# Second attention's logits from one stacked matmul per head pair, half a step at a time, with a new order of pieces on four queues

## The chip, the cores and the metric

The kernel runs on one core of a Trainium2 chip. The metric is the device time of one execution in microseconds (us); lower is better. The core has five engines with a queue each, which run on their own and wait for one another on semaphores: TensorE (PE in the profile; its weight loads are PEld), VectorE (DVE), ScalarE (ACT), GpSimd (POOL) and SyncE (SP), which here only issues DMAs.

## What is computed

Four residual layers over 32 sequences ("batches") of 256 tokens of width 256, with a context of 77 rows for each sequence. The third layer is the one that changes:

```python
qp = jnp.einsum('bld,ed->ble', q, Wq)
scores = jnp.einsum('bld,bmd->blm', qp, kv)
idx = jnp.argmax(scores, axis=-1)
mem = jnp.take_along_axis(kv, idx[..., None], axis=1)
mkv = jnp.einsum('bld,ed->ble', mem, Wkv)
mk, mv = jnp.split(mkv, 2, axis=-1)
logits = jnp.einsum('bhld,bmd->bhlm', qh, mk) * scale
attn = jax.nn.softmax(logits, axis=-1)
out = jnp.einsum('bhlm,bmd->bhld', attn, mv)
```

It has 16 heads of width 16. Layers one and two are a ReLU attention and a feed-forward network with three +1/-1 matrices (widths 1024, 1024, 256). Layer four is a gated feed-forward network that all tokens share plus 64 experts, of which each token takes eight, at most 128 tokens an expert.

## The kernel before

There are two phases. The first goes through the 32 batches as a software pipeline that is written out by hand for each engine: one pass of `body(n)`, which is `first(n)` and then `second(n)`, works on four batches at once: layer one of batch n+1 (`a_` pieces), layer two of batch n (`b_`), layer three of batch n-1 (`c_`) and the shared part of layer four with the routing of batch n-2 (`d_`). Each engine's `first` and `second` list the same pieces in an order of its own; nothing else decides the order. GpSimd has one `body`, in which the scatters of routed rows to a table in DRAM (groups a to k, 16 indirect DMAs a batch) are paced by other engines' semaphores; group j waits until the first logits of its pass are there. The second phase runs the experts and is the same in both kernels, but for where two scratch tiles lie.

Products that must be nearly fp32 are made of fp16 parts: a high part (`_h`) that ScalarE or GpSimd writes and a low part (`_l`, the rest) that VectorE or GpSimd writes.

Layer three of a batch in `first`: `c_qp` projects the queries (feature-major, `qp_h` and `qp_l`), `c_am` and `c_argmax` pick the context row of each token, `c_cnt` and `c_counts` count how often each context row is picked. The softmax then runs over context rows weighted by their count, with rows of count 0 shut out by a large negative number. The 16 heads are two chunks of 8 (HC), the 256 tokens two tiles, so there are four steps r. A step is:

- `c_lg(r)`: logits of 128 tokens by 8 heads by 77 rows in `ps_lg`, two PSUM banks with 4 heads (308 columns) each. Each bank gets four fp16 products: the mask row, high by high, low key by high query, high key by low query. The keys (`kb_h`, `kb_l`, made by GpSimd's `take_keys`) are laid out in blocks so that 64 rows of the array serve a bank.
- `c_max(r)` on VectorE: one maximum over both banks. `c_exp(r)` on ScalarE: eight exponentials, one a head, into `p32`.
- `c_pt(2r)`, `c_pt(2r+1)`: TensorE turns the five 128-column blocks of `p32` (three, then two), ScalarE takes the high part, VectorE the low part.
- `c_av(r)`: TensorE multiplies by the counted values; `c_norm(r)` on VectorE divides.

`c_lg(r)` waits until step r-1's exponentials have left `ps_lg`. TensorE fills these waits with `b_l1(m)`, eighths of the middle product of layer two (16 matmuls of 256 columns each).

For layer one of batch n+1, GpSimd's `ln_norm` writes the normalised rows as `xh` (high and low), and SyncE's `turn_x` turns them by a transposing DMA into `xt0`, which `a_q(n+1)`, the first piece of TensorE's `second`, waits for. SyncE issues in order: store of finished rows (`store_x4`), passing of routed rows to the scatter's buffer (`pass_rows`), `turn_x`, the loads. On VectorE `ln_first(n+1)` makes the statistics that `ln_norm` starts from.

Of the kernel before, what the change touches and what calls it, by code (L numbers as in the profile page):

```python
# [8 lines left out]
F16 = mybir.dt.float16  # L9
# [16 lines left out]
HB = HC // 2  # L26
VW = DH + 1
# [8 lines left out]
NEG = -1e30  # L36
# [6 lines left out]
TURNED = [range(0, 3), range(3, PC)]  # L43
# [50 lines left out]
def build(nc, x, ctxT, maskT, g_xattn, g_ffn, wq0, wk0, wv0, bq0, bk0, bv0, k0, k1, k2, s0, s1, s2,  # L94
          wqT1, wkvT1, wcT1, gates_w, sgu_w, sdown_w, e_wts, out, table):
    es = ExitStack()
    with es:
# [34 lines left out]
        row0 = sb("row0", [P, P], BF16)  # L132
# [4 lines left out]
        halfmask = sb("halfmask", [P, HB])  # L137
        pad_in = sb("pad_in", [P, 1])
# [73 lines left out]
        kr_h, kr_l = sb("kr_h", [P, S2], F16), sb("kr_l", [P, S2], F16)  # L212
        kb_h, kb_l = sb("kb_h", [P, HB, S2], F16), sb("kb_l", [P, HB, S2], F16)
# [6 lines left out]
        mrow = sb("mrow", [P, HB, S2], BF16)  # L220
# [5 lines left out]
        p32 = sb("p32", [P, PC * P])  # L226
        pt_h, pt_l = sb("pt_h", [P, PC, P], F16), sb("pt_l", [P, PC, P], F16)
# [8 lines left out]
        th = sb("th", [P, IS // P, S])  # L236
        ga = sb("ga", [P, 4, S])
# [28 lines left out]
        eth = [sb(f"eth{i}", [P, P]) for i in range(2)]  # L266
        ega = [sb(f"ega{i}", [P, P]) for i in range(2)]
# [24 lines left out]
        x1_copied = sem("x1_copied")  # L292
# [7 lines left out]
        cx_ok, kr_hi = sem("cx_ok"), sem("kr_hi")  # L300
# [4 lines left out]
        lg_rdy, z_ok, p_ok = (many(n, 4) for n in ("lg_rdy", "z_ok", "p_ok"))  # L305
# [84 lines left out]
        def _(sp):  # L390
# [21 lines left out]
            def pass_rows(b, m=None):  # L412
                if m is not None:
                    sp.wait_ge(tr_hi[0], m + 1)
# [6 lines left out]
            def store_x4(b):  # L421
                sp.wait_ge(x4_ok, b + 1)
                sp.dma_start(out[bass.ds(b * S, S)].rearrange("(t p) n -> p t n", p=P), x4[:, :, :]).then_inc(x4_out, 16)
# [18 lines left out]
            sp.wait_ge(consts2, 31)  # L442
# [83 lines left out]
        def _(pool):  # L526
# [12 lines left out]
            g.affine_select(out=row0[:, :], in_=row0[:, :], compare_op=ALU.not_equal, fill=1.0,  # L539
                            base=0, pattern=[[0, P]], channel_multiplier=1).then_inc(consts2, 1)  # L540

# [4 lines left out]
            pool.wait_ge(consts2, 10)  # L546
            g.affine_select(out=headmask[:, :], in_=headmask[:, :], compare_op=ALU.is_gt, fill=0.0,
                            base=DH, pattern=[[DH, HC]], channel_multiplier=-1).then_inc(consts2, 1)
            g.affine_select(out=row0[:, :], in_=row0[:, :], compare_op=ALU.not_equal, fill=1.0,
                            base=-P // 2, pattern=[[0, P]], channel_multiplier=1).then_inc(consts2, 1)  # L550
            pool.wait_ge(consts2, 12)
            g.tensor_tensor(halfmask[:, :], headmask[:, 0:HB], headmask[:, HB:HC], ALU.add).then_inc(consts2, 1)
            g.iota(iota_k[:, :], pattern=[[1, S2]], base=0, channel_multiplier=0,
# [17 lines left out]
            g.memset(p32[:, HC * S2:PC * P], 0.0).then_inc(consts2, 1)  # L571

            g.memset(pool_pad[:, :], 0.0).then_inc(consts2, 1)
            pool.wait_ge(consts2, 31)
# [23 lines left out]
            def take_keys(b):  # L598
# [4 lines left out]
                w(pool, lg_rdy.sem, lg_rdy.nth(3, b - 1))  # L603
# [5 lines left out]
                g.tensor_tensor(kr_l[:, :], kr32[:, :], kr_h[:, :], ALU.subtract).then_inc(handoff, 1)  # L609
                hm = halfmask[:, :].unsqueeze(2).to_broadcast([P, HB, S2])  # L610
                pool.wait_ge(handoff, b + 1)
                g.tensor_tensor(kb_h[:, :, :], kr_h[:, :].unsqueeze(1).to_broadcast([P, HB, S2]), hm, ALU.mult).then_inc(kb_ok, 1)
                g.tensor_tensor(kb_l[:, :, :], kr_l[:, :].unsqueeze(1).to_broadcast([P, HB, S2]), hm, ALU.mult).then_inc(kb_ok, 1)
# [43 lines left out]
            def ln_norm(b):  # L657
# [3 lines left out]
                w(pool, tr_hi[0], b)  # L661
# [4 lines left out]
                if not early(b):  # L666
# [7 lines left out]
                    g.tensor_tensor(xh[:, 1], xn[0][:, :, :], xh[:, 0], ALU.subtract).then_inc(tr_hi[0], 1)  # L674
# [73 lines left out]
        def _(act):  # L748
# [13 lines left out]
            act.wait_ge(consts2, 31)  # L762
# [62 lines left out]
            def c_exp(r, b):  # L825
                act.wait_ge(z_ok.sem, z_ok.nth(r, b))

                if r:
                    act.wait_ge(pt_rdy.sem, pt_rdy.nth(2 * r - 1, b))
                else:  # L830
                    w(act, pt_rdy.sem, pt_rdy.nth(7, b - 1))
                for h in range(HC):
# [1188 lines left out]
```

## Time and profile before

| | |
|---|---|
| median of 3 runs | 1845.79 us (1844.07 to 1846.68) |
| profiled execution, its own time | 1848.02 us |
| its span in the trace | 1846.1 us |
| TensorE busy, share of span | 91% |
| VectorE, ScalarE, GpSimd busy | 71%, 52%, 55% |

The profile comes from one execution. Its own time is 1.9 us above its span and 2.2 us above the median of the timed runs. A batch pass in the middle takes 47.9 us from one point of the loop to the same point of the next; the passes fill most of the span, and the experts' phase the end. A busy share is an average; what bounds a stretch is seen only in its waits. Rows of a timeline (PE, DVE, ACT, POOL, SPq) give start, length, engine, line, operation, tiles and count; a bracket gives idle time before the row and what ended it. A row of the view by stretches gives the stretch, its length, the busy time and instructions of TensorE, its weight loads, VectorE, ScalarE and GpSimd, the granted clock of TensorE as a share of 2.4 GHz, the DMA engines' busy share and GB/s.

### The profile page before, as it was taken

How to read it: one execution, taken by the hardware profiler on the slowest of the kernel's cores; microseconds unless marked ns; L12 is line 12 of the kernel's file. 1: busy time of each engine (PE TensorE's matmuls, PEld its weight loads, DVE VectorE, ACT ScalarE, POOL GpSimd, SP SyncE). 2: the span in 40 equal slices, each digit the busy share in tenths (PEclk: the TensorE clock that was granted, in tenths of full speed). 3: DMA queues.
4: the chain of work that ended last, by engine and by line, in shares of the span. 5: the costliest groups of instructions: out<-in, count | busy, mean ns of one | idle time of the engine just before them, and what ended most of it. 6: DMA issues, size and time to landing. Idle time of an engine off the chain costs nothing.

```text
span 1846.1 us, 51408 instructions
## 1 busy us (share of the span) xinstructions
PE 1683.3 (91%) x17188; PEld 1418.6 (77%) x17188; DVE 1313.5 (71%) x4610; ACT 965.3 (52%) x2789; POOL 1019.9 (55%) x1627
## 2 busy tenths in 40 slices
PE   5799999999999999999999999999999997558875
PEld 4588888888888888888888888888888876347765
DVE  5477777777777777777777777777777775445554
ACT  3455555555555555555555555555555544224443
POOL 4126555566556666655666655666566554344555
PEclk9899999999999999999999999999999999579998
DMA  7501111111111111111111111111011112138886
GB/s 237 139 23 48 49 46 44 47 45 39 30 31 27 37 26 43 29 27 30 27 30 33 26 26 26 26 27 28 19 28 26 27 57 68 48 111 202 202 195 133
DMA packets 134336, 108.98 MB, mean 59 GB/s; under 512 B 70559, under 2 KB 123753, under 8 KB 134296
## 3 DMA queue, kind: packets, MB, share of 16 engines
q1 hardware_dynamic: 100504, 89.30, 16.9%
q0 software_dynamic: 33792, 19.17, 5.9%
q8 instruction: 22, 0.36, 0.1%
q14 instruction: 18, 0.15, 0.0%
HBM read 51.63 MB, written 111.84 MB: 89 GB/s over the span
## 4 chain that ended last, share of the span: by engine, by line
PE 47%; issue 13%; ACT 11%; DVE 11%; DMA 9%; POOL 8%; POOLq 0%; DVEq 0%; ACTq 0%; SPq 0%
PE bank L1126 13%; PE bank L1024 8%; DMA out<-ey,aid 8%; ACT p L833 6%; POOL table L636 5%; PE ps_lg L1186 4%; PE ps_pt L1201 3%; PE ps_yo L1142 3%; PE ps_yo L1024 3%; PE ps_tr L1050 3%; PE bank L1110 3%; PE ps_m L1024 2%; ACT xr L769 2%; DVE rmax L1675 2%; POOL rs L652 1%
## 5 line engine op out<-in xcount | busy, mean ns | idle before, releaser
L636 POOL DMA_INDIRECT table<-xs,slot x496 | 504.4, 1017 | 201.4 <-issue 171.3
L833 ACT ACTIVATE p<-ps_lg,rmax 128x77 f32<-128x77 f32 x1024 | 235.7, 352 | 140.7 <-DVE rmax L1675 138.0
L1126 PE MATMUL bank<-h_h,held 128*128 128x256 f16 x2048 | 265.9, 273 | 4.1 <-DVE h_l L1610 2.0
L1126 PE MATMUL bank<-h_l,held 128*128 128x256 f16 x2048 | 265.4, 273 | 0.0
L578 POOL TENSOR_TENSOR pool_pad<-pad_in 128x1 f32<-128x1 f32 x382 | 74.0, 194 | 304.7 <-DVE slot L1755 127.6
L1126 PEld LDWEIGHTS bank<-h_l,held 128*128 128x128 f16 x2048 | 200.4, 98 | 23.1
L1126 PEld LDWEIGHTS bank<-h_h,held 128*128 128x128 f16 x2048 | 195.1, 98 | 28.6 <-issue 4.4
L652 POOL TENSOR_TENSOR rs<-nt,minushalf 128x2 f32<-128x2 f32 x128 | 92.7, 724 | 183.6 <-DVE nt L1572 165.2
L1610 DVE SCALAR_TENSOR_TENSOR h_l<-bank,h_h 128x512 f16<-128x512 f32 x256 | 175.0, 684 | 10.3 <-ACT h_h L814 5.4
L1675 DVE TENSOR_REDUCE rmax<-ps_lg 128x8 f32<-128x616 f32 x128 | 101.8, 796 | 85.9 <-PE ps_lg L1186 84.8
L736 POOL DMA_INDIRECT out<-ey,aid x64 | 98.7, 1542 | 101.0 <-DVE aid L1956 67.3
L819 ACT ACTIVATE h_h<-bank 128x512 f16<-128x512 f32 x128 | 78.6, 614 | 122.7 <-PE bank L1126 122.7
L839 ACT ACTIVATE pt_h<-ps_pt 128x384 f16<-128x384 f32 x128 | 62.9, 491 | 122.7 <-PE ps_pt L1201 121.5
L814 ACT ACTIVATE h_h<-bank 128x512 f16<-128x512 f32 x128 | 76.4, 597 | 77.6 <-issue 40.6
L1680 DVE TENSOR_TENSOR pt_l<-ps_pt,pt_h 128x384 f16<-128x384 f32 x128 | 70.6, 552 | 64.6 <-ACT pt_h L839 64.2
L1142 PE MATMUL ps_yo<-held,h_h 128*128 128x256 f16 x512 | 116.1, 273 | 0.1
L1142 PE MATMUL ps_yo<-held,h_l 128*128 128x256 f16 x512 | 116.0, 270 | 0.0
L1110 PE MATMUL bank<-xt_h,held 128*128 128x256 f16 x512 | 99.7, 277 | 8.3 <-DVE dn_l L1504 6.0
L1559 DVE BATCH_NORM_STATS2 stats<-x 128x6 f32<-128x256 f32 x256 | 96.0, 417 | 13.4 <-DMA x<-in_x 3.7
L1024 PE MATMUL bank<-xt_h,gu_h 128*128 128x256 f16 x512 | 98.6, 275 | 1.7 <-DVE ac L1764 1.6
L1110 PE MATMUL bank<-xt_l,held 128*128 128x256 f16 x512 | 99.3, 276 | 0.0
L1024 PE MATMUL bank<-xt_h,gu_l 128*128 128x256 f16 x512 | 98.7, 275 | 0.0
(279 smaller groups left out, 4590.9 us busy)
## 6 DMA issues: line engine op xcount, KB each, us to landing
ew<-in_e_wts SPq DMA_DIRECT2D x48, 384.0 KB
table<-xg SPq DMA_DIRECT2D x8, 1284.0 KB, 16.1
xg<-table SPq DMA_DIRECT2D x64, 160.5 KB
xs<-xr SPq DMA_DIRECT2D x31, 320.0 KB, 2.9
x<-in_x SPq DMA_DIRECT2D x32, 256.0 KB
out<-x SPq DMA_DIRECT2D x32, 256.0 KB
table<-xs,slot POOLq DMA_INDIRECT x496
held<-in_e_wts SPq DMA_DIRECT2D x16, 384.0 KB, 4.9
```

What stands on the lines that cost most here:

```text
L636: g.indirect_dma_start(out=table, out_offset=bass.IndirectOffsetOnAxis(ap=slots[:, t, k:k + 1], axis=0), in_=rows[:, t, :], in_offset=None ...
L652: g.tensor_tensor(rs[i][:, :], nt[i][:, 0, :], minushalf[:, :], ALU.pow).then_inc(ln_root[i], 1)
L736: g.indirect_dma_start(out=out, out_offset=bass.IndirectOffsetOnAxis(ap=aid[u][:, 0:1], axis=0), in_=ey[u][:, :], in_offset=None, bounds_c ...
L819: a.activation(h1_h[:, 2 * j:2 * j + 2, :], two(bank[j % 2]), ACT.Relu).then_inc(l1_hi.sem, 1)
L833: ins = a.activation(p32[:, h * S2:(h + 1) * S2], ps_lg[:, h // HB, h % HB * S2:(h % HB + 1) * S2], ACT.Exp, bias=rmax[r % 2][:, h:h + 1])
L1024: ins = mm(out_, s_, m_, start=(start and i == 0), stop=(stop and i == len(seq) - 1))
L1110: ins = mm(two(bank[j % 2])[:, m % 2, :], s_, m_, start=(k == 0), stop=(k == 3))
L1126: ins = mm(two(bank[j % 2])[:, m % 2, :], wb1[:, k, m * P:(m + 1) * P], hp[:, k, :], start=(i == 0 and k == 0), stop=(i == 1 and k == FK - 1))
L1142: ins = mm(two(ps_yo)[:, t, :], hp[:, k, t * P:(t + 1) * P], wb2[:, k, :], start=(i == 0 and k == 0), stop=(i == 1 and k == FK - 1))
L1559: last = v.bn_stats(stats[i][:, t, :], src[:, t, :])
L1610: v.scalar_tensor_tensor(hl[:, 2 * j:2 * j + 2, :], two(bank[j % 2]), 0.0, hh[:, 2 * j:2 * j + 2, :], ALU.max, ALU.subtract).then_inc(lo.s ...
L1675: v.tensor_reduce(rmax[r % 2][:, :].rearrange("p (g h) -> p g h", g=2), lg, AX, ALU.max, negate=True).then_inc(z_ok.sem, 1)
```

## The change

1. **Stacked logits.** The four products become one. The array's 128 rows are cut into four quarters of 32 rows (Q4), that is two heads. `kst` holds the keys: high part, high part, low part (of the 32 rows of a head pair, picked by `lowpart` and `pairmask`), and in the last quarter the mask row. `qst` holds high query, low query, high query and a constant. One full-array matmul of 154 columns gives a pair of heads.
2. **Who stacks.** `qst` has to be filled by copies across partitions: VectorE's `c_stack(c)` makes eight copies of 32x256 for chunk c, two calls a batch; ScalarE's `c_stack` makes four of 32x512 a batch. GpSimd's `take_keys` makes `kst` in place of `kb_h` and `kb_l`, and the mask row is written for 32 rows by 154 columns in place of 128 by 308.
3. **Eight steps.** `c_lg`, `c_max` and `c_exp` work on one bank (4 heads) at a time, eight steps i; `p32`, `pt_h` and `pt_l` are doubled; the steps go chunk by chunk rather than tile by tile; the turned blocks are split two and three.
4. **Order of pieces.** TensorE, VectorE and ScalarE list their pieces anew. TensorE puts `b_l0(3)` ahead of `d_dn(0)`, and `b_l1(0)` and `c_vb` ahead of the first logits.
5. **SyncE.** `turn_x` is issued ahead of `pass_rows`, and has a semaphore of its own (`xh_ok`), for which now `store_x4` waits.

```diff
-            def c_lg(r, b):
+            def c_lg(i, b):
+                r, g_ = divmod(i, 2)
+                c, t = divmod(r, T2)
...
-                else:
-                    pe.wait_ge(p_ok.sem, p_ok.nth(r - 1, b))
+                    pe.wait_ge(qst_a, b + 1)
+                elif r:
+                    pe.wait_ge(p_ok.sem, p_ok.nth(i - 2, b))
+                if t == 0 and g_ == 0:
+                    pe.wait_ge(qst_ok, 2 * b + c + 1)
...
-                for i, (keys, queries) in enumerate([(mrow, None), (kb_h, qp_h), (kb_l, qp_h), (kb_h, qp_l)]):
-                    for g_ in range(2):
-                        rows = slice(g_ * 64, (g_ + 1) * 64)
-                        ins = mm(ps_lg[:, g_, 0:HB * S2], row0[rows, :] if queries is None else queries[rows, c, tt], keys[rows, :, :],
-                                 start=(i == 0), stop=(i == 3))
+                for at in range(HP // 2):
+                    ins = mm(ps_lg[:, g_, at * PH * S2:(at + 1) * PH * S2], qst[:, c, g_ * (HP // 2) + at, tt], kst[:, :, :], start=True, stop=True)
...
+            def c_stack(c, b):
+
+                dve.wait_ge(qp_lo, b + 1)
+                w(dve, lg_rdy.sem, lg_rdy.nth(7, b - 1))
+                for p in range(HP):
+                    mine = slice(p * Q4, (p + 1) * Q4)
+                    v.tensor_copy(qst[Q4:2 * Q4, c, p, :], qp_l[mine, c, :])
+                    last = v.tensor_copy(qst[0:Q4, c, p, :], qp_h[mine, c, :])
+                last.then_inc(qst_ok, 1)
...
-                v.tensor_reduce(rmax[r % 2][:, :].rearrange("p (g h) -> p g h", g=2), lg, AX, ALU.max, negate=True).then_inc(z_ok.sem, 1)
+                v.tensor_reduce(rmax[r % 2][:, g_ * HB:(g_ + 1) * HB], ps_lg[:, g_, 0:HB * S2].rearrange("p (h k) -> p h k", k=S2),
+                                AX, ALU.max, negate=True).then_inc(z_ok.sem, 1)
...
             with sp.Fori(3, NB - 2) as n:
-                store_x4(n - 2)
-                pass_rows(n - 2, n + 1)
+                store_x4(n - 2, n + 1)
                 turn_x(n + 1)
+                pass_rows(n - 2)
                 load_ctx(n + 2)
```

The list of ScalarE's stacking and of the order of VectorE's pieces around it:

```diff
+            def c_stack(b):
+
+                act.wait_ge(qp_hi, b + 1)
+                w(act, lg_rdy.sem, lg_rdy.nth(7, b - 1))
+                for p in range(HP):
+                    last = a.activation(qst[2 * Q4:3 * Q4, :, p, :], qp_h[p * Q4:(p + 1) * Q4, :, :], ACT.Copy)
+                last.then_inc(qst_a, 1)
...
                 if on(c):
                     c_counts(c)
-                if on(n):
-                    b_l0(3, n)
+                    c_values(c)
+                    c_stack(0, c)
                 if on(d):
                     d_x4(d)
                 if on(c):
                     c_max(0, c)
+                    c_max(1, c)
                 if on(m) and on(n):
                     ln_first(m)
                 if on(c):
-                    c_max(1, c)
+                    c_stack(1, c)
+                if on(n):
+                    b_l1(0, n)
+                if on(c):
+                    c_max(2, c)
+                    c_max(3, c)
                     c_pt(0, c)
                     c_pt(1, c)
                 if on(d):
                     d_choose(d)
+                if on(c):
+                    c_max(4, c)
+                    c_max(5, c)
+                    c_pt(2, c)
+                    c_pt(3, c)
+                    c_norm(0, c)
```

TensorE's queue in the loop, from the last product of the shared down projection (`ps_yo`) to the turning of the values (`vc,wide`), before (`b_l1` is the pair `bank<-h_h,held` and `bank<-h_l,held`):

```order
L1024 MATMUL ps_yo<-dn_h,ac_l 128x256
L1186 MATMUL ps_lg<-mrow,row 128x308 x2
L1186 MATMUL ps_lg<-kb_h,qp_h 128x308 x2
L1186 MATMUL ps_lg<-kb_l,qp_h 128x308 x2
L1186 MATMUL ps_lg<-kb_h,qp_l 128x308 x2
L1208 MATMUL ps_tr<-vc,wide 128x34 x12
```

and now:

```order
L1050 MATMUL ps_yo<-dn_h,ac_l 128x256
L1146 REGISTER_ALU
L1147 REGISTER_ALU
L1152 MATMUL bank<-h_h,held 128x256 x8
L1152 MATMUL bank<-h_l,held 128x256 x8
L1233 MATMUL ps_tr<-vc,wide 128x34 x12
L1204 ISA
L1210 REGISTER_ALU
L1213 MATMUL ps_lg<-kst,qst 128x154 x4
```

Eight matmuls on half arrays became four on the full array (steps 0 and 1), and one `b_l1` piece and the turning of the values stand ahead of them.

VectorE's queue in the loop from the counted values (`vc`) to the statistics of the next batch (`BN_STATS`), before:

```order
L1664 TENSOR_TENSOR vc<-vc 77x16
L1609 REGISTER_ALU
L1610 SCALAR_TENSOR_TENSOR h_l<-bank,h_h 128x512
L59 REGISTER_ALU
L1774 TENSOR_SCALAR sgc<-sgt,sc 128x2
L1777 SCALAR_TENSOR_TENSOR x<-ps_yo,sgc,x 128x256 x2
L1669 ISA
L1675 TENSOR_REDUCE rmax<-ps_lg 128x8
```

and what now follows those statistics (the `nt` pair ends `ln_first`):

```order
L1603 TENSOR_SCALAR nt<-mv 128x2
L1668 COPY qst<-qp_l 32x256
L1669 COPY qst<-qp_h 32x256
L1668 COPY qst<-qp_l 32x256
L1669 COPY qst<-qp_h 32x256
L1668 COPY qst<-qp_l 32x256
L1669 COPY qst<-qp_h 32x256
L1668 COPY qst<-qp_l 32x256
L1669 COPY qst<-qp_h 32x256
L1641 SCALAR_TENSOR_TENSOR h_l<-bank,h_h 128x512
```

The same eight copies also stand between `vc` and `sgc`; the low part of layer two's fourth piece (`h_l`) has moved ahead of the counts.

SyncE's queue in the loop, before:

```order
L423 DMA out<-x 128x2x256
L414 REGISTER_ALU
L416 ISA
L419 DMA xs<-xr 128x2x320
L409 DMA_TRANSPOSE xt<-xh 128x8x128
```

and now:

```order
L428 DMA out<-x 128x2x256
L414 DMA_TRANSPOSE xt<-xh 128x8x128
L419 ISA
L422 DMA xs<-xr 128x2x320
L62 REGISTER_ALU
```

The turning transfer and the rows' pass have changed places.

## Rows read from the trace of the kernel before

**Rows 1.** Busy time of each engine over one whole pass.
```profile
848.01:895.86 47.85, 47.01 (x508) 39.79 (x505) 36.82 (x130) 27.24 (x81) 28.91 (x50) 1.00 0.11 29
```

**Rows 2.** Timeline of TensorE: start us, us, line, operation, count, idle before.
```profile
842.72 0.25 PE L1167 MATMUL ps_tr<-hot,ones 128*128 128x77 f16 x2 [0.37 <-DVE hot L1648]
...
849.08 0.55 PE L1201 MATMUL ps_pt<-ident,p 128*128 128x128 f32 x3
849.56 0.30 PE L1186 MATMUL ps_lg<-mrow,row 64*128 64x308 bf16 x2
...
849.83 0.29 PE L1186 MATMUL ps_lg<-kb_l,qp_h 64*128 64x308 f16 x2
849.97 0.29 PE L1186 MATMUL ps_lg<-kb_h,qp_l 64*128 64x308 f16 x2
850.19 0.44 PE L1201 MATMUL ps_yo<-ident,p 128*128 128x128 f32 x2
...
853.03 0.30 PE L1186 MATMUL ps_lg<-mrow,row 64*128 64x308 bf16 x2 [0.28 <-ACT p L833]
...
862.44 0.38 PE L1024 MATMUL ps_lg<-xt,wq_h 128*128 128x256 f16 x2
```

**Rows 3.** Timeline of VectorE in the same batch.
```profile
844.63 0.69 DVE L1610 SCALAR_TENSOR_TENSOR h_l<-bank,h_h 128x512 f16<-128x512 f32 x1
845.24 0.22 DVE L1774 TENSOR_SCALAR sgc<-sgt,sc 128x2 f32<-128x2 f32 x1
...
846.29 0.79 DVE L1675 TENSOR_REDUCE rmax<-ps_lg 128x8 f32<-128x616 f32 x1
846.99 0.74 DVE L1559 BATCH_NORM_STATS2 stats<-x 128x6 f32<-128x256 f32 x2
...
850.30 0.80 DVE L1675 TENSOR_REDUCE rmax<-ps_lg 128x8 f32<-128x616 f32 x1 [2.01 <-PE ps_lg L1186]
851.02 0.55 DVE L1680 TENSOR_TENSOR pt_l<-ps_pt,pt_h 128x384 f16<-128x384 f32 x1
...
851.82 0.22 DVE L1713 MAX8 e<-ex 128x8 f32<-128x64 f32 x1
...
852.88 0.55 DVE L1723 TENSOR_SCALAR chosen<-erp 128x128 f16<-128x128 f32 x1
...
853.86 0.80 DVE L1675 TENSOR_REDUCE rmax<-ps_lg 128x8 f32<-128x616 f32 x1
854.57 0.20 DVE L1686 RECIPROCAL rden<-ps_m 128x8 f32<-128x8 f32 x1
...
856.59 0.29 DVE L1733 TENSOR_TENSOR pos<-ps_tr,carry 128x128 f32<-128x128 f32 x1
```

**Rows 4.** Timeline of ScalarE, one step's eight exponentials.
```profile
847.19 1.84 ACT L833 ACTIVATE p<-ps_lg,rmax 128x77 f32<-128x77 f32 x8 [4.21 <-DVE rmax L1675]
```

**Rows 5.** VectorE operations on three tiles, durations ns min/median/max.
```profile
L1723 DVE TENSOR_SCALAR chosen<-erp x32: 205/552/765, 134.6 to 1615.3; 128x128 f16<-128x128 f32 x32
...
L1754 DVE COPY xs<-tokf x31: 169/170/170, 146.8 to 1585.4; 128x2 f32<-128x2 f32 x31
...
L1768 DVE TENSOR_TENSOR ac_l<-ac,ac_h x128: 412/417/429, 117.9 to 1624.4; 128x256 f16<-128x256 f32 x128
```

**Rows 6.** Timeline of GpSimd in the same batch.
```profile
847.09 0.98 POOL L636 DMA_INDIRECT table<-xs,slot  x1 [0.30 <-issue]
848.38 0.72 POOL L652 TENSOR_TENSOR rs<-nt,minushalf 128x2 f32<-128x2 f32 x1 [0.30 <-issue]
...
852.19 1.16 POOL L674 TENSOR_TENSOR xh<-xn,xh 128x512 f16<-128x512 f32 x1 [0.24 <-POOL xh L670]
```

**Rows 7.** Timeline of VectorE at the program's start.
```profile
4.74 2.10 DVE L1571 TENSOR_SCALAR nt<-mv 128x2 f32<-128x2 f32 x1
```

**Rows 8.** SyncE's queue in the same batch, and the turning transfer's time to landing.
```profile
857.88 1.39 SPq L409 DMA_TRANSPOSE xt<-xh  x1
...
DMA to landing us min/median/max: 3.5/3.5/5.3
```

More of the change, by code:

```diff
@@ L26 @@
 HB = HC // 2
+PH = 2
+HP = HC // PH
+Q4 = P // 4
 VW = DH + 1
@@ L225, in build @@
         rmax = [sb(f"rmax{i}", [P, HC]) for i in range(2)]
-        p32 = sb("p32", [P, PC * P])
-        pt_h, pt_l = sb("pt_h", [P, PC, P], F16), sb("pt_l", [P, PC, P], F16)
+        p32 = [sb(f"p32_{i}", [P, PC * P]) for i in range(2)]
+        pt_h = [sb(f"pt_h{i}", [P, PC, P], F16) for i in range(2)]
+        pt_l = [sb(f"pt_l{i}", [P, PC, P], F16) for i in range(2)]
         rden = sb("rden", [P, HC])
@@ L265, in build @@
         eg = [sb(f"eg{i}", [P, C2, P]) for i in range(2)]
-        eth = [sb(f"eth{i}", [P, P]) for i in range(2)]
-        ega = [sb(f"ega{i}", [P, P]) for i in range(2)]
+        eth = [q32[:, 0, i * P:(i + 1) * P] for i in range(2)]
+        ega = [q32[:, 1, i * P:(i + 1) * P] for i in range(2)]
         eac = [sb(f"eac{i}", [P, P]) for i in range(2)]
@@ L570, in _ @@
             g.memset(vc2[:, :, :], 0.0).then_inc(consts2, 1)
-            g.memset(p32[:, HC * S2:PC * P], 0.0).then_inc(consts2, 1)
+            for probs in p32:
+                g.memset(probs[:, HC * S2:PC * P], 0.0).then_inc(consts2, 1)
+            g.memset(lowpart[:, :], 1.0).then_inc(consts2, 1)
+            pool.wait_ge(consts2, 30)
+            g.affine_select(out=lowpart[:, :], in_=lowpart[:, :], compare_op=ALU.is_ge, fill=0.0,
+                            base=-2 * Q4, pattern=[[0, 1]], channel_multiplier=1).then_inc(consts2, 1)
             g.memset(pool_pad[:, :], 0.0).then_inc(consts2, 1)
-            pool.wait_ge(consts2, 31)
+            pool.wait_ge(consts2, 32)
             def plain(site):
@@ L660, in ln_norm @@
                 pool.wait_ge(ln_cf[0], b + 1)
-                w(pool, tr_hi[0], b)
+                if isinstance(b, int) and b <= 3:
+                    w(pool, tr_hi[0], b)
+                else:
+                    pool.wait_ge(xh_ok, b - 3)
                 plain(2)
@@ L673, in ln_norm @@
                     pool.wait_ge(tr_lo[0], b + 1)
-                    g.tensor_tensor(xh[:, 1], xn[0][:, :, :], xh[:, 0], ALU.subtract).then_inc(tr_hi[0], 1)
+                    g.tensor_tensor(xh[:, 1], xn[0][:, :, :], xh[:, 0], ALU.subtract).then_inc(
+                        tr_hi[0] if isinstance(b, int) and b == 2 else xh_ok, 1)
             def body(n):
@@ L838, in c_pt @@
                 blocks = TURNED[k % 2]
-                a.activation(pt_h[:, blocks.start:blocks.stop, :], turned(k), ACT.Copy).then_inc(pt_hi_ok.sem, 1)
+                a.activation(pt_h[k // 2 % 2][:, blocks.start:blocks.stop, :], turned(k), ACT.Copy).then_inc(pt_hi_ok.sem, 1)
             def c_vb(b):
@@ L1222, in c_av @@
                     mine, h0, h1 = parts_of(k)
-                    for half, pt in enumerate((pt_h, pt_h, pt_l)):
+                    for half, pt in enumerate((pt_h[r % 2], pt_h[r % 2], pt_l[r % 2])):
                         ins = mm(ps_m[:, h0 * VW:(h1 + 1) * VW], pt[:, k, :], vb[:, mine, half % 2, :],
@@ L1306, in first @@
                     c_am(c)
+                if on(n):
+                    b_l0(3, n)
                 if on(d):
                     d_dn(0, d)
-                if on(n):
-                    b_l0(3, n)
                 if on(c):
@@ L1909, in last_batch @@
                 d_x4(b)
+            v.memset(qst[3 * Q4:P, :, :, :], FAR)
             ln_first(0)
             split_low(FOR_A)
-            dve.wait_ge(consts2, 31)
+            dve.wait_ge(consts2, 32)
             tr_low(0, 0, xt0_l, xt0_h)
```

254 lines of the change are left out of this document (132 added, 122 removed).

## The prediction

> **What bounds the kernel now.** I read the engines' busy times first, then TensorE's timeline over one pass, then the timelines of those it waits for. A pass of the pipeline takes 47.85 us, and TensorE is busy for 47.01 of it at the full 2.4 GHz (the granted clock reads 1.00); the others lie at 37, 27 and 29 us [rows 1]. TensorE is thus the bound, and in layer three its queue stands still only in short pieces: 0.37 us before the counts and 0.28 us before the third step's logits [rows 2]. A saved matmul counts in full as long as nothing else becomes late. The place where that can happen is the stretch from the first logits to `a_q` (862.44 us in this batch [rows 2]): there VectorE has work nearly all the time. Its one long pause is 2.01 us, waiting for the second step's logits [rows 3].
>
> **The change, part by part.**
>
> *Logits on TensorE.* A step now takes from 849.56 to 850.19, 0.63 us, so 2.5 us a batch. Two halves of 308 columns run side by side, and a pair follows the last one after 0.14 us (849.83 to 849.97) [rows 2]. 308 columns cost 0.14, so 154 cost 0.07; the new form has 8 times 2 of them, 1.1 us. This saves 1.4 us a batch. The waits of TensorE add up to 47.85 - 47.01, 0.8 us [rows 1]. If all of them went and none came, a pass would be 2.2 us shorter.
>
> *Stacking on VectorE.* Sixteen copies of 32x256 in fp16 are new, two calls of eight. No row shows such a copy. Bounds: a copy of two elements takes 0.17 us and 256 elements with fp32 in them 0.42 us [rows 5]; `chosen`, 128 elements with one input, takes 0.205 us when it is quickest [rows 5]. A copy has twice its elements at half the input width, so I take 0.22 us, near `chosen`, and 1.8 us a call. The ends, 0.17 and 0.42, go into the range; starts may also overlap by some 0.1 us, as the maximum's 0.79 us does with the next start 0.70 us on [rows 3].
>
> The Trainium skill (VectorE: DVE Perf Modes, section on two Vector instructions with no wait between them) gives as a model that an instruction whose start quadrant differs from the last one's is held until all earlier ones have finished. These copies change quadrant each time, so by it nothing overlaps and a call is 1.8 us; without it a call would be about 1.0 us. No row of this trace shows the case.
>
> *The chain on VectorE.* In the new order VectorE has no pause left between the values and the last maximum. I lay it out from 844.63, where `vc` is done [rows 3]. A maximum of half the size: 0.79 us for 616 elements and 0.29 for 128 (`pos`) give 0.48 for 308, with the next start 0.38 on. Then, each as start to start: stack 1.8; x4 from 845.24 to 846.29, 1.05; two maxima 0.76; the statistics, from 846.99 until GpSimd takes them up at 848.38 [rows 3, 6], 1.3 at most; stack 1.8; `h_l` 0.6; two maxima 0.76; two low parts (851.02 to 851.82) 0.8; the routing choice (851.82 to 853.86) 2.0; two maxima 0.76; two low parts 0.8; norm 0.45; maximum 0.38; `pos` and its carry 0.45; norm 0.45; a low part 0.35; the last maximum 0.48. The sum is 15.0, which ends at 859.6. Four exponentials follow, half of 1.84 us [rows 4], and the last turned blocks, three in 0.35: 860.9. With some 0.2 us for semaphores `a_q` starts at 861.1 or 861.2, where it starts at 862.44 now. The gain is 1.25 us of the 2.2 that TensorE has to give; the rest becomes new short waits: before the first logits (they need the first stack, 846.4), before the second turned blocks, and before the first product with the values.
>
> *What hides the rest.* ScalarE's four stacking copies are some 2 us more in a pass of which it works 27 [rows 1]; they lie in its pause of 4.21 us before the first exponentials [rows 4], so they cost nothing; without that pause they would put off all exponentials by 2 us. GpSimd's keys are less work than now, and are made a pass ahead. `b_l0(3)` ahead of `d_dn(0)` needs a low part that VectorE gives about 0.3 us late, and takes back the 0.37 us wait at the counts, which now has the down product ahead of it: even.
>
> *SyncE.* The turning transfer starts at 857.88 and lands 3.5 us later, at 861.4, one microsecond ahead of `a_q` [rows 2, 8]. Its input `xh` has been ready since 852.19 + 1.16 = 853.35 [rows 6]. GpSimd's scatters j wait for the first logits, which come some 2.1 us later, so `xh` comes at 855.5; the store goes ahead of the turn (0.4 us), and it lands at 859.5. That is 1.5 us ahead of the new `a_q`, so this part is worth nothing by itself. If GpSimd falls more than 1.5 us behind, it holds `a_q` one for one. Queued behind the turn are the rows' pass and then scatters a, which have some microseconds.
>
> *Sum.* 31 full passes times 1.25 us is 39 us. The profiled execution's own 1848.0 us becomes 1809; it lies 2.2 us above the median of the timed runs, so I forecast **1807 us**. The start gains a memset on VectorE, which sits idle there for its input.
>
> **The rivals.**
>
> *Copies are cheap or overlap, TensorE stays the bound.* At 1.0 us a call the chain ends 1.6 us earlier and TensorE's 2.2 us a pass come out: 31 times 2.2 is 68, so 1778 us. For it: the pause of 2.01 us that the stacks fill. Against: the routing choice still stands in the chain.
>
> *GpSimd blocks the copies: slower.* `chosen` takes 0.205 us at its quickest and 0.552 in the median [rows 5]; in this batch it takes 0.55, from 852.88 to 853.43, where GpSimd's subtraction `xh` ends at 853.35 [rows 3, 6]. At the program's start `nt`, two elements, takes 2.10 us while GpSimd runs memsets [rows 7]. One-input operations of VectorE thus stand still while GpSimd works. The second stack follows the statistics directly, and so does GpSimd's run from `rs` at 848.38 to 853.35, 5.0 us [rows 6], one batch's worth, both set off by the same `nt`. If the copies lose half of that run, 2.5 us, the pass is 1.25 us longer than now: 1885 us; if all of it, 1962. It decides from 1.25 us lost a pass. Against it: a copy needs GpSimd's quiet only for a short time, there are gaps in the run, and the first stack falls where GpSimd waits for the logits.
>
> The Trainium skill (SBUF — State Buffer, Who interferes with whom) states that a copy in a two-port mode and GpSimd exclude each other for a whole instruction, whichever starts first. By that rule the second stack would take about one GpSimd operation per copy, which is this rival; the trace agrees for `chosen`, 0.35 us longer in the median.
>
> *Copies are dear.* At 0.42 us each, 3.2 us more a pass in the chain: 31 times (3.2 - 1.25) is 60, so 1906 us. Against: `chosen`.
>
> *The waits eat it.* With 0.3 us more at each of four hand-overs it comes to 1846 us.
>
> **How the numbers follow.** Forecast 0.40, with a range of its own of 1790 to 1825 (0.7 to 1.8 us a pass); cheap copies 0.20; no change 0.08; GpSimd 0.26; dear copies 0.06. A difference of 0.2% is about what a measurement of this kernel can tell from none. Faster is 0.40 + 0.20 = 0.60, the same 0.08, slower 0.32. Below 1772 (2.4 us a pass) I leave 0.05, above 1885, half of the GpSimd rival and most of the dear copies, 0.15. So the range is 1772 to 1885.
>
> **What the new profile would show.** A pass of 46.6 us; logits of 154 columns 0.07 us apart and no 64-row ones; `qst` copies of 0.2 us, evenly, on VectorE; no pause over 0.5 us on VectorE between the first logits and `a_q`; waits of 0.2 to 0.4 us on TensorE for `qst`, `p` and `pt_l`; the turn landing over a microsecond before `a_q`. I am wrong if the second call's copies have a median of 0.4 us or more while the first's have not (GpSimd), or if TensorE's waits in the stretch exceed 3 us a pass.

## The result, and the profile after

The changed kernel takes 1883.64 us in the median of 9 runs (1879.18 to 1894.55), the kernel before 1844.85 us beside it: a ratio of 1.022, 95% interval 1.020 to 1.025. I had forecast 1807 us, faster. The direction is wrong. The profiled execution took 1894.1 us, its span is 1891.9 us. It lies 10.5 us above the median, about what its seven stretches at the lower clock cost (below), so in the other executions there were probably fewer of them.

A pass first. The view by stretches of the changed kernel, two passes from `a_q` to `a_q` and two microseconds inside the second (columns as in [rows 1]):

```profile
core 0: us, PE busy (x) PEld busy (x) DVE busy (x) ACT busy (x) POOL busy (x), PEclk, DMA share, GB/s
786.90:836.13 49.23, 45.85 (x492) 39.53 (x490) 40.88 (x150) 30.00 (x85) 28.58 (x49) 1.00 0.10 24
885.53:936.33 50.80, 47.51 (x491) 40.42 (x489) 40.84 (x149) 30.00 (x85) 28.66 (x49) 0.97 0.11 27
892.00:894.00 2.00, 2.00 (x12) 1.38 (x10) 1.29 (x2) 0.22 (x1) 1.59 (x3) 0.50 0.00 0
```

TensorE works 1.2 us less than in [rows 1], as it should, yet a pass is 1.4 us longer: its pauses have grown from 0.8 to 3.4 us. The second pass also has a stretch at the lower clock (0.50, which is 1.2 GHz) after TensorE stood still, and is 1.6 us longer still. Between 190 and 1540 us there are seven such stretches, of 3.4 us each; each makes its pass 1.6 us longer, 11 us in all.

Where it stands still is seen in the timeline of TensorE, then VectorE, then GpSimd, at the turn from `first` to `second`:

```profile
887.39 0.24 PE L1050 MATMUL ps_lg<-ctx_h,wkr_l 128*128 128x77 f16 x2
887.74 0.21 PE L1249 MATMUL ps_m<-vb,pt_h 128*128 128x34 f16 x2
...
888.10 0.18 PE L1249 MATMUL ps_m<-vb,pt_l 128*128 128x34 f16 x1
888.13 0.39 PE L1050 MATMUL ps_pt<-wv_h,ctx_h 128*128 128x272 f16 x2
...
890.59 0.99 PE L1258 MATMUL ps_tr<-ident,att 128*128 128x128 f32 x4 [1.61 <-DVE att L1733]
887.41 0.68 DVE L1641 SCALAR_TENSOR_TENSOR h_l<-bank,h_h 128x512 f16<-128x512 f32 x1
890.00 0.21 DVE L1731 RECIPROCAL rden<-ps_m 128x8 f32<-128x8 f32 x1 [1.91 <-remote]
890.25 0.29 DVE L1733 TENSOR_TENSOR att<-ps_m,rden 128x128 f32<-128x128 f32 x1
887.17 1.04 POOL L644 DMA_INDIRECT table<-xs,slot  x1 [0.55 <-issue]
888.52 0.97 POOL L644 DMA_INDIRECT table<-xs,slot  x1 [0.30 <-issue]
```

The last product of `c_av(3)` ends at 888.28. VectorE has been free since 888.09, and `rden` needs nothing but that product. It starts at 890.00. The trace can't name what ended the pause and says "remote": no instruction ends near the semaphore's update. The view of one tile tells how often:

```profile
L1731 DVE RECIPROCAL rden<-ps_m x128: 194/198/209, 92.9 to 1642.1; 128x8 f32<-128x8 f32 x128
its engine sat idle before it (us, times) until:
  remote: 52.1, 27
```

Once in each pass of the loop but one, 1.9 us each time. The exception points at the cause. Here are the rows of that pass, same engines:

```profile
493.97 0.18 PE L1249 MATMUL ps_m<-vb,pt_l 128*128 128x34 f16 x1
...
495.10 0.66 PE L1258 MATMUL ps_tr<-ident,att 128*128 128x128 f32 x4 [0.25 <-DVE att L1733]
494.51 0.21 DVE L1731 RECIPROCAL rden<-ps_m 128x8 f32<-128x8 f32 x1 [0.55 <-PE ps_m L1249]
493.04 1.04 POOL L644 DMA_INDIRECT table<-xs,slot  x1 [0.55 <-issue]
497.56 0.98 POOL L644 DMA_INDIRECT table<-xs,slot  x1 [3.48 <-issue]
```

The second scatter came 3.2 us later than usual (497.56 and not some 494.4), the product was reported 0.3 us after its end, and the pass took 47.9 us. So my theory (1): while GpSimd runs a scatter, the completion signals of some of TensorE's products are held until a quarter to half a microsecond after the scatter's end (889.49 to 889.98 here for `c_av(3)`; the keys' signal comes at 888.47, behind the first scatter's end at 888.21). In the changed order VectorE has the slots ready 0.7 us behind the start of `a_q` (886.27 against 885.53). Before it was 2.9 us (865.30 against 862.44 [rows 2]). So the first scatters of a batch, group a, now fall on the keys' products and on `c_av(3)`. Behind them TensorE's new order has `c_att`, which waits, with nothing to fill. Rivals: (2) the changed orders on VectorE or TensorE make the wait by themselves; (3) GpSimd's being busy at that place does it, whatever it runs.

The records of semaphores give a measure that no row shows: how long after the modelled end of a product its signal comes. It is 0.01 us as a rule. Medians over the passes from 200 to 1500 us, worked out from those records, for all kernels of this study (in us; `av3` is `c_av(3)`, `keys` the last product of the keys ahead of it, `a_vals` the 272-column products behind it; the last two columns are the starts of the two scatters a, or of the two that are then first, from the end of the keys' products):

```
kernel              mean pass  late: keys  av3   a_vals  scatters start, from keys' end
before                47.94          0.01  0.01  0.01     1.68  3.02
changed               49.51          0.84  1.71  1.08    -0.46  0.89
a_late                47.81          0.01  0.01  0.01     2.80  4.14
s_first               49.35          0.85  1.79  1.16    -0.48  0.87
slots_last            48.61          0.01  0.01  0.01     1.89  3.23
before_slots_early    48.42          0.81  1.29  0.66    -1.28  0.07
one_scatter           47.99          0.83  0.37  0.01    -0.49  3.08
act_copies            47.23          0.01  0.01  0.01     2.73  4.07
norm_then_slots       49.02          0.01  0.01  0.01     3.38  4.73
rows_first            48.59          0.01  0.01  0.01     2.55  3.89
plain_ops             47.86          0.01  0.01  0.01     2.79  4.14
max_between           47.30          0.01  0.01  0.01     2.83  4.18
k_early               48.47          0.01  0.01  0.01     2.56  3.94
```

### The profile page after: what moved, and what is told of

Same layout as the page of the kernel before. It is cut to its first block, busy times and chain, and to the rows that moved or that the text cites. A ratio compares the mean times of both kernels' runs of the same rounds, so it can differ in the third digit from the quotient of the medians.

```text
span 1891.9 us, 51693 instructions
## 1 busy us (share of the span) xinstructions
PE 1661.6 (88%) x16676; PEld 1422.4 (75%) x16676; DVE 1445.4 (76%) x5251; ACT 1053.6 (56%) x2917; POOL 1010.2 (53%) x1628
## 3 DMA queue, kind: packets, MB, share of 16 engines
q1 hardware_dynamic: 100504, 89.30, 16.5%
## 4 chain that ended last, share of the span: by engine, by line
PE 43%; DVE 30%; issue 11%; DMA 9%; another core or an unknown queue 3%; ACT 2%; POOL 2%; DVEq 1%; POOLq 0%; SPq 0%; ACTq 0%
PE bank L1152 9%; PE bank L1050 8%; DMA out<-ey,aid 8%; PE ps_yo L1168 6%; PE ps_m L1050 4%; DVE h_l L1641 4%; DVE rmax L1719 4%; DVE pt_l L1725 4%; DVE qst L1668 3%; PE ps_lg L1213 3%; PE ps_tr L1076 2%; DVE qst L1669 2%; PE bank L1136 2%; PE ps_lg L1120 2%
## 5 line engine op out<-in xcount | busy, mean ns | idle before, releaser
L644 POOL DMA_INDIRECT table<-xs,slot x496 | 498.8, 1006 | 203.5 <-issue 179.2
L854 ACT ACTIVATE p<-ps_lg,rmax 128x77 f32<-128x77 f32 x1024 | 242.7, 341 | 146.9 <-DVE rmax L1719 146.9
L1152 PE MATMUL bank<-h_h,held 128*128 128x256 f16 x2048 | 273.6, 278 | 4.4 <-DVE h_l L1641 2.5
L584 POOL TENSOR_TENSOR pool_pad<-pad_in 128x1 f32<-128x1 f32 x382 | 81.2, 213 | 308.5 <-PE ps_lg L1213 135.9
L1152 PEld LDWEIGHTS bank<-h_h,held 128*128 128x128 f16 x2048 | 200.1, 100 | 33.4 <-issue 4.0
L660 POOL TENSOR_TENSOR rs<-nt,minushalf 128x2 f32<-128x2 f32 x128 | 98.0, 766 | 232.9 <-DVE nt L1603 227.6
L1719 DVE TENSOR_REDUCE rmax<-ps_lg 128x4 f32<-128x308 f32 x256 | 112.6, 471 | 22.1 <-PE ps_lg L1213 20.3
L1249 PE MATMUL ps_m<-vb,pt_h 128*128 128x34 f16 (+1 forms) x1280 | 66.9, 183 | 42.4 <-DVE pt_l L1725 39.4
L1249 PEld LDWEIGHTS ps_m<-vb,pt_h 128*128 128x128 f16 x1280 | 55.4, 96 | 64.7 <-DVE pt_l L1725 34.3
L1050 PE MATMUL bank<-xt_l,gu_h 128*128 128x256 f16 x512 | 98.6, 275 | 0.0
```

The lines of the kernel that those rows point to most:

```text
L644: g.indirect_dma_start(out=table, out_offset=bass.IndirectOffsetOnAxis(ap=slots[:, t, k:k + 1], axis=0), in_=rows[:, t, :], in_offset=None ...
L660: g.tensor_tensor(rs[i][:, :], nt[i][:, 0, :], minushalf[:, :], ALU.pow).then_inc(ln_root[i], 1)
L854: ins = a.activation(p32[r % 2][:, h * S2:(h + 1) * S2], ps_lg[:, g_, h % HB * S2:(h % HB + 1) * S2], ACT.Exp, bias=rmax[r % 2][:, h:h + 1])
L1050: ins = mm(out_, s_, m_, start=(start and i == 0), stop=(stop and i == len(seq) - 1))
L1152: ins = mm(two(bank[j % 2])[:, m % 2, :], wb1[:, k, m * P:(m + 1) * P], hp[:, k, :], start=(i == 0 and k == 0), stop=(i == 1 and k == FK - 1))
L1249: ins = mm(ps_m[:, h0 * VW:(h1 + 1) * VW], pt[:, k, :], vb[:, mine, half % 2, :], start=(k == 0 and half == 0), stop=(k == PC - 1 and half ...
```

## Experiments on the hold

**a_late: the scatters away.**

```diff
-                paced = {"b": (tr_rdy[4], b + 2), "f": ...
+                paced = {"a": (tr_rdy[4], b + 2), "f": ...
```

> The changed kernel, with GpSimd's first pair of scatters of a pass (group a) held until TensorE has turned the second attention's result (it waits for the semaphore of c_att), so that no scatter runs while av3 and a_vals do. Theory 1 (a scatter that runs on GpSimd holds back the completion signals of TensorE's short products): av3 is reported 0.2 us after its last matmul and not 1.9 us, the wait of TensorE for att falls from 1.61 us to 0.3 or less, a pass takes 47.9 us and not 49.2, the clock stays whole; 1884 minus 28 times 1.35 and minus some 10 us for the six passes with a slow clock, so 1838 to 1848 us. Theory 2 (VectorE's new order, h_l ahead of the third norm, or TensorE's order makes the wait): no change, 1884 us.

Measured: 1845.58 us, ratio 0.998 (0.997 to 0.999). VectorE, TensorE and GpSimd at the same place:

```profile
914.62 0.21 DVE L1731 RECIPROCAL rden<-ps_m 128x8 f32<-128x8 f32 x1 [0.23 <-PE ps_m L1249]
914.40 0.18 PE L1249 MATMUL ps_m<-vb,pt_l 128*128 128x34 f16 x1
...
915.21 0.66 PE L1258 MATMUL ps_tr<-ident,att 128*128 128x128 f32 x4
916.76 1.04 POOL L644 DMA_INDIRECT table<-xs,slot  x1 [0.55 <-issue]
```

The product ends at 914.58 and is reported at once; TensorE doesn't wait for `att`, and the loop has no stretch at the lower clock. One wait on GpSimd gives back the whole loss and a little more. Orders on VectorE and TensorE are untouched, so theory 2 falls.

**plain_ops: other work in the scatters' place** (on a_late).

```diff
+                if not isinstance(n, int):
+                    pool.wait_ge(slots_ok, d + 1)
+                    ...
+                    for spare in (eg[0], eg[1], ...):
+                        g.tensor_tensor(spare[:, :, :], both, both, ALU.add)...
                 if on(d):
                     scatter(d, 'a')
```

> a_late, with four additions of 128x256 elements on GpSimd, some 2.4 us in all, at the place in its order where the changed kernel has its first pair of scatters (behind the slots, ahead of the held scatters); they compute nothing that is used. Theory 1 (it is the scatter, and not GpSimd's being busy, that holds TensorE's signals): the signals of the keys, av3 and a_vals stay on time (0.01 us), a pass of 47.8 us, 1845 us, or up to 0.3 us a pass more if the copies or transfers on VectorE slow down. Theory 3 (any work of GpSimd's at that place does it): av3 1.7 us late, a pass of 49.2 us, 1884 us.

Measured: 1840.50 us, 0.995 (0.994 to 0.997). GpSimd, then VectorE:

```profile
865.90 1.18 POOL L714 TENSOR_TENSOR eg<-ident 128x256 f32<-128x256 f32 x2 [1.04 <-DVE slot L1809]
867.04 1.18 POOL L714 TENSOR_TENSOR ey<-ident 128x256 f32<-128x256 f32 x2
867.79 0.21 DVE L1740 RECIPROCAL rden<-ps_m 128x8 f32<-128x8 f32 x1 [0.23 <-PE ps_m L1258]
```

GpSimd is busy from 865.90 to 868.22, right over the products, and the signals of keys, av3 and a_vals are on time. Theory 3 falls. What no run separates is GpSimd's own part of a scatter from its transfer: the held scatters took both away.

**one_scatter: the dose.**

```diff
-GROUPS = {"a": range(0, 2), "b": range(2, 3), ...
+GROUPS = {"a": range(0, 1), "b": range(1, 3), ...
```

> The changed kernel, with the second scatter of GpSimd's first pair moved into the next group, which waits for c_att; the first one stays where it was. Theory 1 (the signal waits for the end of the scatter that runs then, and some 0.5 us): the keys' signal is still 0.84 us late, av3's only 0.3 to 0.4 us, as in the one pass of the changed kernel in which the second scatter came late; a pass of 47.9 to 48.0 us, 1845 to 1855 us. Theory 2 (whatever GpSimd does, a short run of products with other work behind it is reported late once the slots come early): av3 stays 1.7 us late, 1884 us.

Measured: 1848.53 us, 0.999 (0.997 to 1.000). The keys are 0.83 us late, av3 0.37: all as expected of theory 1. It is the second scatter that made the wait dear.

**before_slots_early: the same fault put into the kernel before.**

```diff
                     c_norm(2, c)
+                if on(d) and on(n):
+                    d_slots(d)
+                if on(c):
                     c_pt(6, c)
                     c_pt(7, c)
-                if on(d) and on(n):
-                    d_slots(d)
```

> The kernel before, with one line moved: d_slots ahead of the last two low parts on VectorE, in a pause of 2.07 us, so that the scatters start some 2.2 us earlier, at 0.3 us before and 1.1 us after the end of the keys' products, as in the changed kernel. Theory 1: av3 is reported some 1.8 us late, c_att waits 1.0 to 1.4 us though a_s stands ahead of it, a pass takes 48.9 to 49.2 us: 1875 to 1885 us. Theory 2 (the wait comes from the changed orders alone): no change, 1845 us within 4.

Measured: 1866.07 us, 1.008 (1.006 to 1.010). TensorE, VectorE, GpSimd:

```profile
873.99 1.09 PE L1087 MATMUL ps_lg<-q,kp 128*77 128x256 f32 x4 [0.61 <-ACT kr L786]
874.00 0.21 DVE L1686 RECIPROCAL rden<-ps_m 128x8 f32<-128x8 f32 x1 [2.41 <-PE ps_m L1224]
871.02 1.04 POOL L636 DMA_INDIRECT table<-xs,slot  x1 [0.55 <-issue]
872.37 0.97 POOL L636 DMA_INDIRECT table<-xs,slot  x1 [0.30 <-issue]
```

One line moved into a pause of VectorE costs 15 us (1866.07 against 1850.64 for the kernel before beside it). The hold is there, but I had its size wrong: the scatters came 1.0 us earlier than I had counted, av3 was 1.3 and not 1.8 us late, and TensorE waited only 0.61 us, for the keys. With `a_s` ahead of `c_att` the late `att` costs nothing.

**s_first: TensorE's order undone.**

```diff
                     a_vals(m)
+                    a_s(m)
                 if on(c):
                     c_att(c)
```

> The changed kernel, with TensorE's product a_s again ahead of c_att, as in the kernel before; GpSimd's scatters stay where they are. Theory 1: the completion signal of av3 is still 1.7 to 1.9 us late, but 0.9 us of work stands in the wait, and the clock stays up: a pass of 48.3 us, 1850 to 1862 us. Theory 2 (TensorE's order is the cause of the wait itself): the signal of av3 comes 0.2 us after its last matmul and a pass takes 47.2 us or less: 1830 us.

Measured: 1890.32 us, 1.021 (1.020 to 1.023): no gain, and neither number met. The signals are as late as before. `a_s` does fill the wait (only 0.21 us is left at `c_att`), but TensorE's waits have moved:

```profile
889.01 1.09 PE L1113 MATMUL ps_lg<-q,kp 128*77 128x256 f32 x4 [0.41 <-ACT kr L798]
890.31 0.66 PE L1258 MATMUL ps_tr<-ident,att 128*128 128x128 f32 x4 [0.21 <-DVE att L1732]
896.61 1.13 PE L1120 MATMUL ps_lg<-v32r,l 77*128 77x256 f32 x4 [0.84 <-DVE l L1629]
```

The 0.84 us is for `a_l`, which the change has put behind the moments of layer three on VectorE.

**slots_last: VectorE's old place for the slots.**

```diff
-                if on(d):
-                    d_slots(d)
                 if on(c):
                     c_pt(6, c)
                     c_norm(2, c)
                     c_pt(7, c)
+                if on(d):
+                    d_slots(d)
```

> The changed kernel, with the routing's slots (d_slots) again at the end of VectorE's first half, behind the last two low parts, as in the kernel before. The slots come about 1.4 us later, and the scatters with them; the last low parts come 1.7 us earlier. Theory 1: av3 ends before the first scatter starts, its signal is on time, and the waits for pt_l before av3 (0.3 us) go too: a pass of 47.6 us, 1830 to 1845 us. Theory 2: the order of h_l and norm stays, so the wait for att stays at 1.6 us: 1875 to 1884 us.

Measured: 1871.40 us, 1.012 (1.010 to 1.013), between the two. None of the three signals is late, as expected, but `c_att` still waits 0.99 us: now the slots (1.5 us) and `h_l` stand ahead of the third norm, 2.1 us together (922.49 to 924.55).

**norm_then_slots** (on a_late; the norm ahead of both):

```diff
+                if on(c):
+                    c_norm(3, c)
+                if on(d):
+                    d_slots(d)
                 if on(n):
                     b_l1(1, n)
```

> The changed kernel with the scatters held as in a_late, and VectorE's order at the turn of the halves: the last two low parts, the third norm, then the slots (2.1 us), then h_l. The last low parts come 1.7 us earlier, so the wait of 0.3 us before av3 goes, and att comes 0.7 us earlier: 0.3 to 0.5 us a pass, 1830 to 1838 us, unless h_l, now 2 us later, makes TensorE wait: then 1845 us or more.

Measured: 1880.82 us, 1.017 (1.016 to 1.019). Now `h_l` is late: TensorE waits 1.40 us for it ahead of the next middle product, 44.4 us in all. VectorE's slots, 1.5 us here and 2.0 us at the changed kernel's place, have no free place around the turn of the halves; the changed kernel's own place, ahead of the last low parts, is the best of the three once the scatters are held.

## Experiments on the chain and the transfer

**act_copies: half of the second stacking call on ScalarE** (on a_late).

```diff
                 last.then_inc(qst_a, 1)
+                for p in range(HP):
+                    last = a.activation(qst[0:Q4, 1, p, :], qp_h[p * Q4:(p + 1) * Q4, 1, :], ACT.Copy)
+                last.then_inc(qst_a, 1)
...
-                    last = v.tensor_copy(qst[0:Q4, c, p, :], qp_h[mine, c, :])
+                    if c == 0:
+                        last = v.tensor_copy(qst[0:Q4, c, p, :], qp_h[mine, c, :])
```

> The changed kernel with the scatters held as in a_late, and four of the eight copies of the second stacking call (the high parts) on ScalarE, in its pause of 2.9 us before the second group of exponentials. If VectorE's chain, not TensorE, sets the stretch from the first logits to a_q (theory 1), 0.9 us less in it takes 0.6 to 0.9 us off the waits of TensorE for pt_l (0.65 and 0.55 us): 28 times 0.75 is 21, so some 1825 us where a_late has 1845. If the chain isn't the bound (theory 2: the waits come from ScalarE's exponentials and the turning), no change: 1845 us.

Measured: 1826.50 us, 0.988 (0.986 to 0.991), faster than both kernels and the fastest of this study. 0.9 us less on VectorE shortens a pass by 0.58 us (47.81 to 47.23): VectorE's chain does set this stretch. ScalarE's four copies take 1.69 us and hide in its pause:

```profile
884.96 1.69 ACT L845 ACTIVATE qst<-qp_h 32x256 f16<-32x256 f16 x4
887.85 0.97 ACT L857 ACTIVATE p<-ps_lg,rmax 128x77 f32<-128x77 f32 x4 [1.20 <-DVE rmax L1725]
896.83 0.31 PE L1218 MATMUL ps_lg<-kst,qst 128*128 128x154 f16 x2 [0.73 <-ACT p L857]
```

**max_between** (on act_copies): the maxima 4 and 5 inside the routing choice.

```diff
                 rch.did(v.reciprocal(er8[:, :], es8[:, :]))
+                for i in between:
+                    c_max(i, b + 1)
```

> act_copies, with the two maxima of the third step (c_max 4 and 5) in the middle of the routing choice on VectorE, ahead of chosen and xr, as soon as their logits are there. In act_copies TensorE waits 0.73 us for the third step's exponentials, which wait 1.19 us for these maxima. If VectorE's order in the chain is what makes this wait, it goes, and comes back in part before a_q: 0.3 to 0.7 us a pass, 1807 to 1818 us. If ScalarE's own run of exponentials and blocks sets the end by now: 1826 us.

Measured: 1827.77 us, 0.990 (0.988 to 0.992): nothing gained. The wait of 0.73 us goes, and two others stand in its place, 0.26 and 0.52 us ahead of `c_av(0)` and `c_av(2)`. Order alone gains nothing here; what counts is the work in the chain.

**rows_first: SyncE's old order** (on a_late).

```diff
                 store_x4(n - 2, n + 1)
-                turn_x(n + 1)
                 pass_rows(n - 2)
+                turn_x(n + 1)
```

> The changed kernel with the scatters held as in a_late, and SyncE's old order: the rows' pass ahead of the turning transfer. By my prediction this part of the change is worth nothing, since the turn lands some 2.7 us ahead of a_q: within 2 us of a_late, 1845 us. Rival: the rows' pass, which waits for work of the routing, holds the turn up past a_q: 1850 us or more.

Measured: 1868.75 us, 1.010 (1.007 to 1.013), 23 us slower than a_late. SyncE, TensorE, then VectorE and GpSimd:

```profile
919.21 0.40 SPq L428 DMA_DIRECT2D out<-x  x1
922.77 0.63 SPq L422 DMA_DIRECT2D xs<-xr  x1
923.45 1.38 SPq L414 DMA_TRANSPOSE xt<-xh  x1
926.95 0.50 PE L1050 MATMUL ps_lg<-xt,wq_h 128*128 128x256 f16 x3 [0.83 <-DMA xt<-xh]
919.09 0.48 DVE L1772 SCALAR_TENSOR_TENSOR xr<-ex,er,chosen 128x64 f32<-128x64 f32 x2
920.64 0.97 POOL L644 DMA_INDIRECT table<-xs,slot  x1 [0.30 <-issue]
```

The rows' pass goes out at 922.77, and the turn, whose input is there, only behind it at 923.45, 3.8 us behind the store. The pass doesn't wait for the routed rows `xr`, which are done at 919.57. It overwrites the buffer `xs`, so it waits until the last scatter of the batch before it (group k) has landed: that one runs until 921.61, the last update of the scatters' semaphore comes at 922.71, and SyncE's wait on it ends at 922.72. My prediction had called this part of the change worth nothing.

**k_early: the last scatters of a batch away from the seventh logits** (on a_late).

```diff
                     scatter(e, 'j')
+                    scatter(e, 'k')
                 if on(m):
                     ln_norm(m)
-                if on(e):
-                    scatter(e, 'k')
```

> a_late, with GpSimd's last pair of scatters of a batch (group k) moved ahead of the first layer's normalisation, so that it no longer runs while TensorE gives the seventh logits. Theory 1: the seventh logits are reported on time (0.85 us late in a_late), VectorE's pause of 0.62 us ahead of their maximum goes, and a_q comes 0.3 to 0.5 us earlier: 28 times 0.4 is 11, so some 1834 us where a_late has 1845. Against it: the normalised rows come 2.6 us later, and the turning transfer lands about when a_q could start; if it comes later than that, a_q waits for the transfer and the time is 1845 to 1860 us. Rival (the pause is VectorE's own, waiting for TensorE's work and not for its signal): pause and time stay.

Measured: 1860.12 us, 1.008 (1.006 to 1.010). First the changed kernel, then k_early, VectorE at the seventh maximum (and in k_early TensorE at `a_q`):

```profile
932.56 0.48 DVE L1719 TENSOR_REDUCE rmax<-ps_lg 128x4 f32<-128x308 f32 x1 [0.56 <-PE ps_lg L1213]
```

```profile
867.79 0.47 DVE L1718 TENSOR_REDUCE rmax<-ps_lg 128x4 f32<-128x308 f32 x1
873.08 0.61 PE L1049 MATMUL ps_lg<-xt,wq_h 128*128 128x256 f16 x4 [1.38 <-DMA xt<-xh]
```

The pause is gone and with it a wait of TensorE for a low part, as theory 1 has it; the case written down against it came true too: the transfer lands late, and `a_q` waits 1.38 us. Without that wait a pass would be 48.47 - 1.38 = 47.1 us, 0.7 us less than in a_late. That last step is worked out and not run.

## Why the prediction was wrong, point by point

**Logits on TensorE: right.** The changed timeline has 154-column products 0.07 us apart, and TensorE's work falls by 1.2 us a pass, where I had 1.4.

**Copies: right in size.** The view of one line gives, for each half of the sixteen:

```profile
L1668 DVE COPY qst<-qp_l x256: 216/217/327, 81.0 to 1627.3; 32x256 f16<-32x256 f16 x128
L1669 DVE COPY qst<-qp_h x256: 214/216/327, 81.3 to 1627.5; 32x256 f16<-32x256 f16 x128
```

I took 0.22 us and 1.8 us a call; the first call takes 1.87 us and the second 2.0. Starts lie 0.23 us apart, so nothing overlaps, and the rival of cheap copies falls; with it agrees the model of the Trainium skill (VectorE: DVE Perf Modes, section on two Vector instructions with no wait between them), by which a change of quadrant holds each copy until the last has ended.

**GpSimd blocks the copies: wrong, though its 1885 us is the time that came.** The start of the second call, VectorE and then GpSimd:

```profile
923.90 0.33 DVE L1668 COPY qst<-qp_l 32x256 f16<-32x256 f16 x1
924.24 0.25 DVE L1669 COPY qst<-qp_h 32x256 f16<-32x256 f16 x1
924.50 0.22 DVE L1668 COPY qst<-qp_l 32x256 f16<-32x256 f16 x1
923.20 0.98 POOL L644 DMA_INDIRECT table<-xs,slot  x1 [0.30 <-issue]
924.20 0.79 POOL L660 TENSOR_TENSOR rs<-nt,minushalf 128x2 f32<-128x2 f32 x1
```

The second call's copies have the same median as the first's (0.218 and 0.217 us). Only its first two are slower in a pass, 0.33 and 0.25 us: the first beside the end of a scatter, the second at the start of `rs`; the third takes 0.22 us though `rs` still runs. Of the exclusion that the Trainium skill states (SBUF — State Buffer, Who interferes with whom), these copies show no more than that. A time that a rival shares with the result proves nothing: the rival's own mark, a median of 0.4 us in the second call, is missing. Nor does it speak for my range that 1883.64 us lies inside it, 1.4 us below its upper end: that end stood for this rival and the dear copies, and neither came.

**The chain on VectorE: mis-sized by 0.9 us.** I had 16.5 us from the first copy to `a_q`; it is 17.45 (918.88 to 936.33 in the pass shown). Most pieces fit within 0.1 us, and the routing choice is 0.17 us shorter than I took it (928.09 to 929.92). Three are longer: the second call takes 2.0 us and not 1.8; the pause of 0.56 us ahead of the seventh maximum; and 1.7 us from the last maximum to `a_q`, not 1.5. The pause comes from group k's scatters (k_early). I had written that no pause over 0.5 us would be seen here.

**The step that failed.** I followed GpSimd's queue for `xh` alone, and wrote of the scatters a only that they "have some microseconds". I never laid the moved scatters beside TensorE's products. `d_slots` in a new place moved a pair of them 2.1 us nearer to `a_q`, onto `c_av(3)`, and that price, 1.7 us a pass with the slow clock that follows (49.51 to 47.81), was in no term of my sum. Of the 1.7 us some 0.3 is the slow clock (five of the 25 passes of that mean, 1.6 us each). The medians of the timed runs, 1883.64 and 1845.58 over 28 passes, give 1.4. TensorE's second half, where `c_att` lost the piece ahead of it, had no term either.

**SyncE: wrong.** I placed the turn by `xh` and by the store, and took the rows' pass from the old trace, where it goes out at 857.2. That pass waits for the landing of scatters k. In the kernel before the second of them starts at 855.04, 7.4 us ahead of `a_q`; in rows_first it starts at 920.64, 5.5 us ahead of the time at which `a_q` could have started. GpSimd comes to it later because group j waits for the first logits, which I had counted for `xh` and not for this. So the old SyncE order would have cost 0.8 us a pass (48.59 against 47.81). The change was right to move it; a part "worth nothing by itself" has to be priced in the new order and not in the old.

**The sum.** Forecast 46.6 us a pass, measured 49.5 in the profiled execution. The hold by scatters a is 1.7 of the 2.9 (a_late); the hold on the seventh logits some 0.7 (worked out from k_early, not run); 0.5 is left, of which the second call and the chain's end are 0.4.

What stays open: which signals are held. In the kernel before, 54 of 56 that fall 1.1 to 1.3 us after a scatter's start are late, by 0.30 us in the median, and none of 674 that fall over 1.5 us after one; in the changed kernel 26 of 757 of these are, by 0.2 us, always the same product of `c_av`. But most signals inside a scatter's time are on time: in the kernel before, only 79 of 378 that fall within 1.1 us of a start are late, and the turned result of `c_att` is never among them. No run here tells what picks them. That s_first gained nothing is explained from its waits alone.

## What to carry to other kernels

When a pause has no releaser in the trace, look at what GpSimd issues in the two microseconds before its end, and compare with a pass in which that came later. Before work is moved, list every transfer and scatter that is paced by it, and lay each beside the products of TensorE that someone waits for; one wait on the scatters was worth more here than 1.4 us of matmuls. Price a queue's order in the new program: what stands ahead of a transfer there may come later than it did.

## What was not expected of the hardware

- Indirect DMAs on GpSimd (1.0 us each) hold the completion signals of products on TensorE: a product that ended inside the first was reported 0.8 us late, one that ended between two back to back 1.7 us late, 0.5 us after the second one's end, and 0.37 us late with the second taken away; 2.3 us of additions on GpSimd at the same place hold nothing (0.01 us).
- It seems to be the signal, not the product. In the pass shown av3's signal comes at 889.98 and that of `a_vals` at 890.06, 0.08 us apart, though between them lie six products of 272 columns that take 0.7 us.
- TensorE fell to the lower clock for 3.4 us after such a wait in some passes and not in others with the same wait; each time cost 1.6 us.
